# Sharing the opening between two kinds of cores, and summing four mixing units on the Vector engine

**Trace summary.** How to read it: one execution, slowest core, us unless ns; L and a number is a source line. 1 busy time by engine, 2 the same in 40 slices (tenths; PEclk the granted TensorE clock), 3 DMA queues, 4 the chain that set the end, 5 groups by cost and what they waited for, 6 DMA issues and landing times.

```text
span 389.4 us, 6376 instructions; the slowest of 8 cores (385.9 to 389.4 us)
## 1 busy us (share of the span) xinstructions
PE 372.9 (96%) x1918; PEld 171.9 (44%) x1918; DVE 254.5 (65%) x428; ACT 131.8 (34%) x180; POOL 66.4 (17%) x131
## 2 busy tenths in 40 slices
PE   2699899999999999999999999999999999999996
PEld 0374344444444444444444444444444444444443
DVE  2457788778778778777877887667666633444334
ACT  1432554543443443444235333332222322211221
POOL 1542324123223222222122121101000000000000
PEclk9989999999999999999999999999999999999999
DMA  4999999959879859979658507893900155455522
GB/s 120 234 170 224 218 230 255 236 122 189 151 171 203 178 108 215 190 133 196 124 106 161 114 1 136 168 244 103 197 21 0 55 145 157 148 146 163 149 95 85
DMA packets 32150, 59.01 MB, mean 152 GB/s; under 512 B 17904, under 2 KB 18160, under 8 KB 29808
## 3 DMA queue, kind: packets, MB, share of 16 engines
q0 software_dynamic: 4320, 25.17, 36.5%
q1 hardware_dynamic: 11664, 29.37, 23.6%
q10 hardware_dynamic: 16128, 4.03, 7.6%
HBM read 73.50 MB, written 6.29 MB: 205 GB/s over the span
## 4 chain that ended last, share of the span: by engine, by line
PE 86%; DMA 8%; DVE 2%; POOL 1%; issue 1%; ACT 1%; DVEq 0%; POOLq 0%; ACTq 0%; SPq 0%
PE pv L292 35%; PE pk L292 25%; PE pk L390 11%; PE pr L292 11%; DMA w_kvr<-w 4%; DMA xbuf<-x 3%; PE pm L305 2%; DMA outr<-x 2%; PE pt L286 1%; DVE s_st L420 1%; ACT xn L563 1%; POOL s_rstd L694 1%; POOL s_nmr L697 0%; DVE y_sb L545 0%; POOL s_vep L691 0%
## 5 line engine op out<-in xcount | busy, mean ns | idle before, releaser
L292 PE MATMUL pk<-xnt,w_kvr 128*128 128x512 bf16 (+1 forms) x528 | 121.9, 374 | 4.2 <-DMA w_kvr<-w 4.1
L292 PE MATMUL pv<-xnt,w_kvr 128*128 128x512 bf16 (+1 forms) x528 | 122.2, 375 | 0.0
L484 DVE TENSOR_TENSOR_SCAN y_sb<-s_dec,carry,kv_sb 128x512 f32<-128x512 f32 x64 | 82.2, 1285 | 5.1
L292 PEld LDWEIGHTS pk<-xnt,w_kvr 128*128 128x128 bf16 x528 | 49.9, 98 | 64.9 <-issue 12.5
L292 PEld LDWEIGHTS pv<-xnt,w_kvr 128*128 128x128 bf16 x528 | 52.0, 99 | 58.9
L477 DVE TENSOR_TENSOR kv_sb<-k_sb,pv 128x512 f32<-128x512 f32 x64 | 44.0, 687 | 41.2 <-PE pv L292 39.6
L594 ACT COPY k_sb<-pk 128x512 f32<-128x512 f32 x64 | 37.4, 585 | 76.9 <-PE pk L292 76.8
L390 PE MATMUL pk<-xnt,w_m 128*128 128x512 bf16 x192 | 45.4, 379 | 0.0
L292 PE MATMUL pr<-xnt,w_kvr 128*128 128x512 bf16 x192 | 45.4, 379 | 0.0
L292 PE MATMUL pv<-outr,w_o 128*128 128x512 bf16 (+1 forms) x192 | 44.5, 375 | 0.0
L626 ACT ACTIVATE k_sb<-pk,s_bias 128x512 f32<-128x512 f32 x24 | 16.5, 688 | 62.4 <-PE pk L390 62.4
(11 more groups left out here) (55 smaller groups left out, 187.5 us busy)
## 6 DMA issues: line engine op xcount, KB each, us to landing
wst<-wsel POOLq DMA_DIRECT2D x16, 1024.0 KB, 9.6
outr<-x SPq DMA_DIRECT2D x20, 512.0 KB, 7.6
w_kvr<-w POOLq DMA_DIRECT2D x12, 512.0 KB, 20.8
xbuf<-x SPq DMA_DIRECT2D x12, 512.0 KB, 8.9
xbuf<-xt SPq DMA_DIRECT2D x24, 256.0 KB, 3.5
yt<-kv_sb SPq DMA_DIRECT2D x12, 256.0 KB, 2.3
yt<-y_sb SPq DMA_DIRECT2D x11, 256.0 KB, 2.3
w_o<-wo POOLq DMA_DIRECT2D x2, 1024.0 KB, 13.6
```

The lines of the kernel that those rows point to most:

```text
L292: mm = e.matmul(bank[:, lo:hi], weights[:, base + db * P: base + (db + 1) * P], moving[:, db * CH + lo: db * CH + hi], start=(db == 0), st ...
L484: e.tensor_tensor_scan(out=y_sb[n % 2][:, 1:1 + CH], data0=s_dec[:, eb:eb + 1].broadcast_to((P, CH)), data1=kv_sb[n % 2][:], initial=carry ...
```

**Old kernel.**

| what | value |
|---|---|
| time, median of 3 | 391.21 us (391.07 to 392.26) |
| the profiled execution: its own time | 391.0 us |
| span of its slowest core, core 1 (shown below) | 389.4 us |
| spans of the even cores 0, 2, 4, 6 | 386.7, 387.2, 387.7, 385.9 us |
| spans of the odd cores 1, 3, 5, 7 | 389.4, 387.7, 386.0, 387.9 us |
| busy on core 1: TensorE, DVE, ScalarE, GpSimd | 372.9, 254.5, 131.8, 66.4 us |
| DMA, busy tenths of the first five slices of 9.7 us | 4 9 9 9 9 |
| DMA, GB/s in the same slices | 120, 234, 170, 224, 218 |
| first instruction of DVE: core 1, core 0 | 4.48 us, 8.72 us |
| first product with weights: core 1, core 0 | 17.95 us (after 2.15 us idle, ended by the first weights), 17.57 us |
| granted TensorE clock, 18 to 24 us: core 1, core 0 | 0.72, 1.00 |

**Reference program.**

```python
xn = layernorm(x)                       # x: 4 x 4096 x 1024 float32
k, v, r = xn @ Wk.T, xn @ Wv.T, sigmoid(xn @ Wr.T)
kv = k * v
# along the sequence: wkv = state + eu * kv; state = exp(-exp(time_decay)) * state + kv
s = (r * wkv) @ Wo.T
# one mixed matrix out of K = 8 chosen adapters
w_m = sum(weights[j] * W[ids[j]] for j in range(8))
g = silu(xn @ w_m.T + sum(weights[j] * b[ids[j]] for j in range(8)))
return x + s * g
```

**Patch.** Both kinds now run one and the same opening (tiles 0 to 3 and the first four products), and the branch on the kind comes after it. Ahead of the opening stands a block of waits that no core runs and every core jumps over. The identity matrix comes with the constants in one transfer. Row tiles 0 to 3 are issued at once, tiles 4 to 8 by GpSimd's queue between the weights, in an order of each kind's own. Of the 16 units of w_m the first twelve stay with TensorE and ScalarE; the last four are summed by DVE in eight steps each. SECOND takes its outputs block by block (`second_rest`), so that the blocks 4 to 7, which need the summed part, come later.

```diff
+N_SUM = 4
+N_PM = N_MIX - N_SUM
+N_ADP = 8
+MIXED = ([(db, 0) for db in range(NB)] + [(db, 1) for db in range(NB)])
...
+PE_WORDS, DVE_WORDS, ACT_WORDS, POOL_WORDS = 231, 55, 42, 49
...
+    def stats_tiles(self, slot):
+
+        return [t for t in range(TPC, self.tiles())
+                if tr_slot(t) - self.near.get(t, LEAD) == slot]
...
+def second_rest():
+
+    return [("f", m, ob) for ob in range(NB) for m in range(3)
+            if m < 2 or ob < NB - N_END]
...
-FIRST = Half(0, 5, 2, 3, 6, KV[0:3] + R[0:1] + KV[3:4] + R[1:2] + KV[4:6] + R[2:3] + KV[6:8] + R[3:4],
-             [2, 4, 6, 7, 7], list(range(12, 38, 2)) + [44, 52, 60], [32, 36],
+FIRST = Half(0, 5, 2, {4: 2, 5: 2, 6: 2, 7: 2, 8: 1, 9: 2}, 6,
+             KV[0:2] + R[0:1] + KV[2:3] + R[1:2] + KV[3:5] + R[2:3] + KV[5:7] + R[3:4] + KV[7:8],
+             list(range(12, 36, 2)), [32, 36],
              [(m, ob) for m in range(3) for ob in range(NB)], first_rest())
-SECOND = Half(5, 3, 3, 3, 2, KV + R, [1, 2, 3, 4, 5],
-              [13, 17, 21, 25, 29, 33, 37, 40, 43, 46, 49, 51, 54, 57, 60, 62],
+SECOND = Half(5, 3, 3, {8: 2}, 2, KV + R,
+              [13, 17, 21, 25, 29, 33, 37, 40, 43, 46, 49, 51],
               [54, 58],
-              [], [("f", m, ob) for m in range(3) for ob in range(NB)][:-N_END])
+              [], second_rest())
...
+    def tensor_opening(e):
...
+        rows = xnt[0]
+        e.wait_ge(v_warm, 1)
+        e.wait_ge(q_x[0], 16)
+        spin(8)
+        e.wait_ge(q_cst, 16)
+        transpose_tile(e, 0, head_bank[0], head_bank[0])
+        spin(3).then_inc(t_warm, 1)
+        transpose_tile(e, 1, head_bank[1], head_bank[1])
+        spin(3)
+        e.wait_ge(v_xnt, 2)
+        e.wait_ge(q_w[0], 16)
+        block_product(e, pk[0], w_kvr, 0, rows, 0, HC)
+        transpose_tile(e, 2, head_bank[2], head_bank[2])
+        block_product(e, pv[0], w_kvr, D, rows, 0, HC)
+        e.wait_ge(q_w[1], 16)
+        block_product(e, pk[1], w_kvr, W_POS, rows, 0, HC)
+        e.wait_ge(v_xnt, 1)
+        transpose_tile(e, 3, head_bank[3], last_head_bank)
+        block_product(e, pv[1], w_kvr, W_POS + D, rows, 0, HC)
+        e.wait_ge(a_head, 1)
+        e.wait_ge(v_xnt, TPC)
+        block_product(e, pk[0], w_kvr, 0, rows, HC, CH).then_inc(t_k, 1)
+        block_product(e, pv[0], w_kvr, D, rows, HC, CH).then_inc(t_v, 1)
+        block_product(e, pk[1], w_kvr, W_POS, rows, HC, CH).then_inc(t_k, 1)
+        block_product(e, pv[1], w_kvr, W_POS + D, rows, HC, CH).then_inc(t_v, 1)
+
+    def tensor_program(e, half):
+        def transposes(t, bank):
             if t > TPC and t != LATE:
...
-        e.wait_ge(a_wm, N_MIX)
...
+        summed = next(gi for gi, (kind, m, ob) in enumerate(half.rest) if ob >= NB // 2)
         for gi, (kind, m, ob) in enumerate(half.rest):
+            if gi == summed:
+                e.wait_ge(v_wm, N_SUM)
...
+        e.memset(wst[0][:, 0:CH], 0.0).then_inc(v_warm, 1)
+        e.memset(carry[:], 0.0).then_inc(v_zero, 1)
+        row_stats(e, FIRST, 0)
+        row_stats(e, FIRST, 1)
+        row_stats(e, FIRST, 2)
+        keep_first(0)
+        row_stats(e, FIRST, 3)
         keep_first(1)
-        stats(3)
         keep_first(2)
         keep_first(3)
...
+    def sum_step(e, half, step):
+
+        i, k = divmod(step, N_ADP)
+        u = N_PM + i
+        db, oc = MIXED[u]
+        acc = xn[0][:].bitcast(F32)
+        part = wst[u % 2][:, k * CH:(k + 1) * CH]
+        weight = s_cst[:, C_SELW + k:C_SELW + k + 1]
+        if k == 0:
+            e.wait_ge(q_mix[u % 2], 16 * (u // 2 + 1))
+            if i == 0:
+                e.wait_ge(q_tr[0], 16 * half.transfers_before(half.tiles(), 0))
+            else:
+                e.wait_ge(v_wm, i)
+            e.tensor_scalar(out=acc, in0=part, scalar1=weight, scalar2=None,
+                            op0=ALU.mult).then_inc(v_sum, 1)
+        elif k < N_ADP - 1:
+            e.wait_ge(v_sum, (N_ADP - 1) * i + k)
+            e.scalar_tensor_tensor(out=acc, in0=part, scalar=weight, in1=acc,
+                                   op0=ALU.mult, op1=ALU.add).then_inc(v_sum, 1)
+        else:
+            e.wait_ge(v_sum, (N_ADP - 1) * i + k)
+            e.scalar_tensor_tensor(out=w_m[:, db * D + oc * CH: db * D + (oc + 1) * CH],
+                                   in0=part, scalar=weight, in1=acc,
+                                   op0=ALU.mult, op1=ALU.add).then_inc(v_wm, 1)
...
+                if half is SECOND and c == half.n_chunk - 1:
+                    sum_step(e, half, eb)
+                for t in half.stats_tiles(n):
+                    row_stats(e, half, t)
...
+        if half is FIRST:
+            for step in range(N_SUM * N_ADP):
+                sum_step(e, half, step)
...
+            if half is SECOND and gi < N_ADP * (N_SUM - 1) // 2:
+                sum_step(e, half, N_ADP + 2 * gi)
+                sum_step(e, half, N_ADP + 2 * gi + 1)
...
+    def scalar_first(e):
+        e.wait_ge(g_half, 1)
+        e.activation(s_warm[:], s_half[:], AF.Exp)
+        normalize_tile(e, FIRST, 0)
+        e.wait_ge(q_cst, 16)
+        e.activation(s_expd[:], s_cst[:, C_TDEC:C_TDEC + 8], AF.Exp).then_inc(a_expd, 1)
+        e.activation(s_eu[:], s_cst[:, C_TFIR:C_TFIR + 8], AF.Exp).then_inc(a_consts, 1)
+        normalize_tile(e, FIRST, 1)
...
-        for t in range(TPC, half.tiles()):
+        rows_landed(e, half, N_ROWS - 1)
...
-            if before is None:
-                e.wait_ge(q_w[half.x_after[t - TPC]], 16)
-            else:
-                e.wait_ge(a_norm, max(before, t - LOOKAHEAD) + 1)
-                e.wait_ge(q_x[half.rows_at(t)], 16 * half.rows_use(before))
+            e.wait_ge(a_norm, max(before, t - LOOKAHEAD) + 1)
+            rows_landed(e, half, before)
             load_rows(e, t, half.rows_at(t))
...
+    def gpsimd_first_loads(e):
         load_w(e, 3)
-        scale_and_shift(e, 3)
-        for i in range(4, N_W):
+        load_w(e, 4)
+        load_w(e, 5)
+        load_rows(e, 4, 4)
+        load_w(e, 6)
+        load_rows(e, 5, 5)
+        load_w(e, 7)
+        load_w(e, 8)
+        load_rows(e, 6, 6)
+        load_w(e, 9)
+        load_rows(e, 7, 7)
+        load_w(e, 10)
+        load_w(e, 11)
+        load_rows(e, 8, 8)
+
+    def gpsimd_second_loads(e):
+        load_rows(e, 4, 4)
+        load_w(e, 3)
+        load_rows(e, 5, 5)
+        load_w(e, 4)
+        load_rows(e, 6, 6)
+        load_w(e, 5)
+        load_rows(e, 7, 7)
+        load_w(e, 6)
+        load_w(e, 7)
+        load_rows(e, 8, 8)
+        for i in range(NB, N_W):
             load_w(e, i)
...
+    def kind_ahead(e):
+        kind = e.to_reg(e.partition_id() % 2)
+        return kind, e.mark_branch_hint_location(kind)
+
+    def skip_words(e, kind, count):
+        with e.If_eq(kind, 2):
+            for _ in range(count):
+                e.wait_ge(v_warm, 1)
 
     def newest():
         return bass.BassInstruction(list(nc.all_instructions())[-1])
 
-    def either(e, program):
-        with e.If(e.partition_id() % 2 == 1):
+    def either(e, program, kind, ahead=None):
+        with e.If_ne(kind, 0):
+            if ahead is not None:
+                newest().branch_hint(ahead)
             end = e.mark_branch_hint_location()
             program(e, SECOND)
         newest().branch_hint(end)
...
+            skip_words(e, kind, PE_WORDS)
+            tensor_opening(e)
+            either(e, tensor_program, kind, ahead)
 
...
-            load_rows(e, 0, 0)
-            load_rows(e, 1, 1)
-            e.wait_ge(q_x[0], 16)
-            load_rows(e, 2, 2)
-            load_rows(e, 3, 3)
-            either(e, sync_program)
+            for t in range(TPC):
+                load_rows(e, t, t)
+            either(e, sync_program, e.to_reg(e.partition_id() % 2))
```

More of the change, by code:

```diff
@@ L32 @@
 LATE = 2 * TPC - 1
+LEAD = 3
+POOL_ROWS = range(TPC, N_ROWS)
 C_TDEC, C_TFIR, C_SELW, C_SELP, C_BSEL, C_MASK = 0, 8, 16, 24, 26, 90
@@ L38, with __init__ @@
 W_POS = 2 * D
+PE_WORDS, DVE_WORDS, ACT_WORDS, POOL_WORDS = 231, 55, 42, 49
 class Half:
-    def __init__(self, n_warm, n_main, transfers_from, lead, ring_from, weights, x_after, mix_slots,
+    def __init__(self, n_warm, n_main, transfers_from, near, ring_from, weights, mix_slots,
                  wo_slots, ahead, rest):
@@ L108, in rows_use @@
     def rows_use(self, t):
+        if t in POOL_ROWS:
+            return 0
         return 1 if t < N_ROWS else 1 + self.rows_use(self.rows_before(t))
@@ L156, in build_program @@
     d_wsel = nc.dram_tensor("wsel", [N_MIX, P, 8 * CH], F32, kind="ExternalInput").ap()
-    d_cst = nc.dram_tensor("cst", [P, N_CST], F32, kind="ExternalInput").ap()
-    d_identb = nc.dram_tensor("identb", [P, P], BF16, kind="ExternalInput").ap()
+    d_cst = nc.dram_tensor("cst", [P, N_CST + P // 2], F32, kind="ExternalInput").ap()
     d_yt = nc.dram_tensor("yt", [D, TOK], F32, kind="ExternalOutput").ap()
@@ L176, in build_program @@
     carry = sb("carry", [P, NB], F32)
```

(184 more changed lines are left out.)

18 lines of the change are left out of this document (7 added, 11 removed).

**Outcome.** Run time went up by 3.2%.

The changed kernel took 403.83 us (median of 4, 402.93 to 404.17) against 391.45 us before (median of 4): ratio 1.0323, 95% interval 1.0304 to 1.0342, 3.2% slower. The forecast was 389.2 us.

The account below looks back on a forecast made before the run. The odd cores, bound by TensorE nearly from end to end, were to decide the time: -3.0 (opening) - 2.6 (units) + 3.4 (stall) = -2.2 us, so 389.0, stated as 389.2 us for branch losses, range 387.2 to 391.8 us.

Parts of the forecast that it names:

- The opening gives 3.0 us: Opening of the odd cores: earlier row tiles and weights take 3.0 us off, less than 4.65 us of TensorE's waits there.
- the padding jump: Jump new on odd cores, delaying their opening: it gives 0.5 us instead of 3.0; with the low clock, about 393 us.
- The new order of the transfers shortens the waits for weights, tile 8 behind them being worth 2.4 us: Opening's loads: four row tiles sent at once, tile 8 behind the eighth key-value block, half a megabyte at about 218 GB/s.
- Four mixing units fewer save 2.6 us: TensorE on both kinds: a unit costs 0.55 us and makes the next product 0.10 us longer; four fewer save 2.6 us.
- TensorE stands idle for 3.4 us ahead of product 12: Odd cores: product 12 waits for four DVE operations after product 11, 0.86 us apart, about 3.4 us lost.
- The low clock behind the stall: Odd cores, part of the way to no gain: 3.4 us of idleness lowers TensorE's clock, costing 1.7 us.
- The even cores gain more, and it counts for nothing: Even cores: they sum while projecting ahead without waiting and gain more, but the odd cores decide the time.

**Why the prediction was wrong.**

**The main cause.** The changed kernel is 12.4 us slower (3.2%) because its opening is later, not earlier: on the odd cores, which are the slowest, TensorE starts the last half product of the opening (the last of eight products over 256 tokens each) at 33.8 us instead of 24.95 (mean of four cores). That is 8.9 of the 11.8 us by which their spans grew. Two things delay it. ScalarE now reads the core's number after its second tile, at 16 us, while rows and weights are being loaded (on core 1 the DMA engines' busy share was 0.36 from 16 to 18 us and 0.9 or more from 18 to 24); the two reads took 8.3 us on core 1, a load of ScalarE's function table took 1.28 us more, and the third tile was normalized at 26.2 us, 10.4 us after the second. And GpSimd now jumps over a block of unrun words before its opening; with four row tiles on the way, it issued the first weights 6.6 us after the first tile had landed on core 1, and 2.9 to 5.3 us after it on the other odd cores, where before it took 0.6 us on core 1. The weights lost that time outright: on core 1 the DMA engines' busy share was 0.17 from 10 to 11 us and 0.03 from 11 to 12. With the read moved to the front of ScalarE's program alone the kernel took 399.1 us (ratio 1.0179), with GpSimd's block left out alone 398.7 us (1.0130), with both 395.5 us (1.0073, interval 1.0043 to 1.0103): 2.5 of the 3.2% are gone.

The Trainium skill, "Runtime: NRT & Kernel Launch", section "Instruction fetch mechanics", says that a taken branch whose target is outside the two pages of instructions that an engine holds makes it fetch the target page by DMA before it goes on. Such a fetch would fit what GpSimd did: it stood 6.57 us with its wait met, 0.6 us without the jump, and 1.7 us with the jump and the rows sent in pairs. But no run here shows that the target of its jump lay outside those pages. Packets of the instruction queues are recorded at 8 to 11 us on the odd cores 1, 3 and 7, where the kernel before had none between 4 and 16 us, but they are there without GpSimd's block too (9 to 11 us), as the other engines still jump; with the rows in pairs they came at 4 to 9 us.

**Point by point.**

- *The opening gives 3.0 us.* This is the step that failed. It counted what TensorE had waited for (weights, a late tile, 4.65 us in all) and what freeing the transfers would bring, and took the engines' own start as given. The opening cost 8.9 us instead. The forecast had named the padding jump as the strongest way to no gain, but priced it at 2.5 us and by the wrong engine: DVE started at 4.41 us on core 1, against 4.48 before, while GpSimd and ScalarE came late. The trace of the kernel before held the warning: the read of the number by GpSimd at 22.2 us took 2.1 + 1.4 us on core 1, and by SyncE at 8.1 us 3.4 + 1.8 us, off the path there.
- *The new order of the transfers shortens the waits for weights, tile 8 behind them being worth 2.4 us.* This didn't show. With ScalarE's read moved and GpSimd's block left out the opening was as fast as before, but TensorE waited 5.0 us for weights on core 1 (4.1 us in the kernel before) and 3.3 us in the mean of the odd cores (2.3 us before), and the stretch from the opening to the end of DVE's work was 363.9 us instead of 360.7. About 2.3 us of these 3.2 are the sum's, as estimated below; the rest may be the longer waits for weights. In the changed kernel itself the stretch grew by only 1.1 us, since TensorE came so late that it never waited for weights.
- *Four mixing units fewer save 2.6 us.* This agrees with what was measured: with all 16 units on TensorE and no sum in the new opening (399.8 us), the stretch behind the opening became 2.1 us shorter on the odd cores. By estimate 2.3 us were to go there: four units at 2.6 us come back, and the stall and the low clock described below, 4.9 us, go. The price of a unit was not measured by itself.
- *TensorE stands idle for 3.4 us ahead of product 12, the first that needs the part of w_m that DVE sums.* Right: 3.43 us on core 1 and 3.4 us on the three other odd cores. The summing steps took 0.75 us each and stood just where the forecast had them.
- *The low clock behind the stall.* Named as a risk of 1.7 us and left out of the forecast; it came. The product behind the stall took 3.23 us from start to start instead of 1.73, 1.5 us more; on core 1 the stretch from 340 to 360 us had a granted clock of 0.91, against 1.00 in the new opening without the sum. So moving the sum to DVE doesn't pay: put alone into the kernel before, it gave a ratio of 1.0047 (1.0000 to 1.0094).
- *The even cores gain more, and it counts for nothing.* They lost: their spans were 394.3 us in the mean instead of 386.9, with the opening 6.0 us later. On the four odd cores the spans were 399.6 us, so these still decided the time.
- *The end.* 1.9 us that no step spoke of: the span ends 3.94 us after DVE's last instruction instead of 2.08. It was 2.08 us with the sum alone in the kernel before, 3.14 us with the new opening alone, and 3.8 to 3.9 us with both.

**What stays open.** The new opening alone gave +1.8% and the sum alone +0.5%, together less than the 3.2% of both. Why is not shown; ScalarE's reads took anything from 2.9 to 8.3 us on the cores of one execution of the changed kernel, so that the opening varies by itself. Why these reads are slow is not shown either: that they wait among the row and weight transfers fits their times, but no run took the transfers away. What makes the tail longer was not tried: on core 1 the last store landed 2.5 us after its issue instead of 1.7, and SyncE's next step came 1.0 us after that instead of 0.1. That GpSimd stood still for want of its next words is inferred from times; the packets don't name an engine.

**What to carry over.**

Put whatever an engine needs from memory for its control flow, the core's number first of all, ahead of its first work and off the path: the pair of reads that took 2.3 us on GpSimd at 1 us took 8.3 us on ScalarE at 16 us, on the same core. Even where it took 6.3 us at the front of ScalarE's program it held up nothing. Before transfers are brought forward, look at what else has to pass the same DMA engines in those microseconds, perhaps the engines' own instructions too, and price a jump by the branch rows of the kernel that has one. A sum that is moved to an engine with idle time should be finished before it is needed, or the engine that was to be relieved stands idle, here for 3.4 us and 1.5 us more at the low clock. An order of steps that ends one product earlier was not tried.

**What the runs showed of the hardware.**

- A jump on TensorE into far code is dear even where a hint stands long before it: on core 0 of the changed kernel the branch to the even kind's program took 6.88 us, and TensorE stood idle for 4.95 us. Before, where it came first, it took 4.12 us. On the four even cores it was 5.2 to 6.9 us after and 4.1 to 6.0 us before, so that the hint bought nothing that shows. The first row is of before, the second of after, both core 0 (ns, start in us).

```profile
L745 PEldq COMPARE_BRANCH  x1: 4119/4119/4119, 5.3 to 5.3; - x1
```

```profile
L867 PEldq COMPARE_BRANCH  x1: 6883/6883/6883, 33.4 to 33.4; - x1
```

- In the changed kernel ScalarE loads its function table again behind the jumped-over block and behind the branch on the kind: 1.28 us ahead of tile 2 and 1.28 us ahead of the first copy of k, where the kernel before had one load in the first 38 us on core 1. With the second, DVE waited 2.2 us for k; before, it waited 1.2 us at the same place. Core 1, after:

```profile
24.91 1.28 ACT L628 ACT_TABLE_LOAD   x1 [7.85 <-issue]
...
34.84 1.28 ACT L668 ACT_TABLE_LOAD   x1 [1.14 <-PE pk L304]
...
36.82 0.69 DVE L536 TENSOR_TENSOR kv_sb<-k_sb,pv 128x512 f32<-128x512 f32 x1 [2.21 <-ACT k_sb L668]
```

- A read at the start isn't always short: moved to the front, ScalarE's pair took 3.7 and 2.6 us on core 1, where GpSimd's pair, begun 0.4 us earlier, took 0.8 and 1.7 us. It was over before the first tile had to be normalized.
